# Row thresholds without an all-partition step, fp32 distances, adjacency on GpSimd and DMA transposes in a nearest-neighbour graph convolution

**Profile.** The page is one execution under the profiler, slowest core; times in us unless marked ns, Lnnn a source line. Parts: engine busy times, 40 slices in busy tenths (PEclk is TensorE's granted clock), DMA queues, the critical chain, the costliest instruction groups (busy, mean ns, idle before and its releaser), DMA issues.

```text
span 392.7 us, 4813 instructions
## 1 busy us (share of the span) xinstructions
PE 203.9 (52%) x1500; PEld 134.3 (34%) x1522; DVE 178.9 (46%) x918; ACT 148.7 (38%) x247; POOL 75.8 (19%) x118
## 2 busy tenths in 40 slices
PE   1848584310833492380963483249666530089950
PEld 1214172300613381330543373034244430049420
DVE  6489883403444390403444375031259830413655
ACT  1376574041630574041450661404247503026215
POOL 0022311122111102312111120231211302120203
PEclk9999577655876588685796588567959956579995
DMA  7002100000000300000000300000000000000005
GB/s 239 3 0 93 30 3 0 3 0 1 0 3 3 118 3 0 0 1 2 1 2 1 122 3 0 0 0 3 0 0 3 1 2 0 0 0 3 2 0 214
DMA packets 8311, 8.39 MB, mean 21 GB/s; under 512 B 1426, under 2 KB 6362, under 8 KB 8282
## 3 DMA queue, kind: packets, MB, share of 16 engines
q1 hardware_dynamic: 7562, 7.97, 6.0%
q10 hardware_dynamic: 720, 0.08, 0.1%
HBM read 4.77 MB, written 3.28 MB: 21 GB/s over the span
## 4 chain that ended last, share of the span: by engine, by line
issue 43%; DVE 28%; POOL 13%; PE 8%; ACT 6%; DVEq 2%; ACTq 0%; POOLq 0%
DVE cand L803 10%; PE po L404 4%; DVE top L821 4%; ACT junk L537 3%; DVE H L836 3%; DVE cwork L826 3%; POOL most L706 2%; POOL tr L678 2%; POOL tp L684 2%; POOL xp L672 2%; POOL xr L666 2%; DVEq L841 1%; POOL xn L690 1%; POOL H L697 1%; PE pg L304 1%
## 5 line engine op out<-in xcount | busy, mean ns | idle before, releaser
L803 DVE MAX8 cand<-key 128x8 f32<-128x64 f32 x512 | 79.9, 210 | 0.0
L537 ACT ACTIVATE junk<-H 128x1024 bf16<-128x1024 bf16 x32 | 33.7, 1052 | 105.3 <-POOL H L697 105.0
L821 DVE MAX8 top<-cand 128x8 f32<-128x128 f32 x32 | 9.1, 285 | 141.3 <-POOL most L706 126.5
L339 PE MATMUL pg<-lr 70*128 70x512 bf16 (+1 forms) x113 | 40.1, 480 | 49.9 <-ACT key L509 46.0
L404 PE MATMUL po<-HT,tp 128*128 128x512 bf16 x185 | 47.0, 417 | 33.3 <-issue 33.1
L369 PE MATMUL pt<-xp,H 128*128 128x128 bf16 (+1 forms) x768 | 63.7, 253 | 0.0
L369 PEld LDWEIGHTS pt<-xp,H 128*128 128x128 bf16 x768 | 59.7, 117 | 1.8 <-issue 1.6
L355 PE MATMUL pht<-ident_b,H 128*128 128x128 bf16 x256 | 24.6, 253 | 54.8 <-DVEq L847 52.8
L355 PEld LDWEIGHTS pht<-ident_b,H 128*128 128x128 bf16 x256 | 19.1, 113 | 69.4 <-DVEq L847 64.5
L404 PEld LDWEIGHTS po<-HT,tp 128*128 128x128 bf16 x192 | 20.1, 106 | 59.0 <-issue 41.4
L509 ACT ACTIVATE key<-pg 128x512 f32<-128x512 f32 x64 | 34.7, 587 | 8.4 <-PE pg L339 8.3
(11 more groups left out here) (103 smaller groups left out, 233.2 us busy)
## 6 DMA issues: line engine op xcount, KB each, us to landing
lr<-scratch SPq DMA_DIRECT2D x36, 64.0 KB
out<-xn SPq DMA_DIRECT2D x8, 256.0 KB, 2.1
scratch<-ep SPq DMA_DIRECT2D x3, 384.0 KB, 2.3
x_sb<-x SPq DMA_DIRECT2D x2, 512.0 KB, 3.4
x_sb<-x SPq DMA_DIRECT2D x1, 1024.0 KB, 6.1
cst<-const SPq DMA_DIRECT2D x1, 193.0 KB, 3.7
lr<-scratch SPq DMA_DIRECT2D x6, 6.0 KB
wT<-fc_wT ACTq DMA_DIRECT2D x1, 64.0 KB, 3.7
```

The source lines that it names most:

```text
L339: mm = pe.matmul(pg[:, h, :], lr[0:rows, b % 2, k, t * P:(t + 1) * P], lr[0:rows, b % 2, k + 1, cols], start=start, stop=not start)
L537: act.activation(junk[:, :], H[:, t % HS, :], ACT.Copy, accum_out=dv[:, b, t:t + 1]).then_inc(s["counted"], 1)
L803: ins = dve.max(cand[:, t % 2, c, :], key[:, t % KEYS, c * CHUNK:(c + 1) * CHUNK])
L821: found = signal(dve.max(top[:, r, :], src))
```

**Old kernel.**

| | us |
|---|---|
| measured, median of 3 | 396.51 (395.94 to 397.74) |
| span of the profiled execution | 392.7 |
| PE busy | 203.9 (52%) |
| DVE busy | 178.9 (46%) |
| ACT busy | 148.7 (38%) |
| POOL busy | 75.8 (19%) |

**Computes.**

```python
emb = jnp.einsum('bnc,ec->bne', x_flat, dist_w)
sq = jnp.sum(emb * emb, axis=-1)
d2 = sq[:, :, None] + sq[:, None, :] - 2.0 * jnp.einsum('bne,bme->bnm', emb, emb)
dist = jnp.sqrt(jnp.clip(d2, 0.0))
_, idx = jax.lax.top_k(-dist, 24)
knn_mask = jnp.zeros((B, N, N), bool).at[bi, ni, idx].set(True)
adj = (knn_mask & (dist <= 10.0)) | jnp.eye(N, dtype=bool)[None]
X_lin = x_flat @ fc_w.T + fc_b
Dv = jnp.clip(jnp.sum(adj_f, axis=2), EPS, None)
De = jnp.clip(jnp.sum(adj_f, axis=1), EPS, None)
S = (adj_f / De[:, None, :]) @ adj_f.transpose(0, 2, 1) / Dv[:, :, None]
out_flat = S @ X_lin + x_flat
...   # batch norm over images and pixels, then o * sigmoid(o)
x = x + ...
```

**Patch.**

- The row maximum over all partitions goes. ScalarE takes `Sign(thr - key)` over the tile with an accumulated sum; GpSimd clamps the sum, and a one-column matmul against ones adds it over the 128 rows into PSUM. VectorE copies that number to SBUF and reads it there. Tiles are released three behind instead of two.
- The comparison that makes `H` moves from VectorE to GpSimd. The diagonal is no longer written: the threshold is held below a row's own key by a noise bound.
- Distances are one fp32 matmul per half, of 64 rows (32 embedding rows, norms and ones), instead of two bf16 ones of 128 and 70 rows; the two halves use different partition halves. The pieces and their trip through DRAM go.
- The transposes of `H` and the copies out of PSUM become one DMA transpose per tile on SyncE's queue.
- The gather of an image is spread in pieces of 8 to 14 matmuls over steps of the next image, and the inverse row sums go through DRAM (the last image's over TensorE).
- Filler matmuls run on TensorE at the start; the last image's output is handled in three parts.

```diff
 @block.sync
+        def transpose(b, t):
+            k = b * TILES + t
+            if t == 0 and b > 1:
+                sp.wait_ge(s["o_ready"], 2 * (b - 1))
+            sp.wait_ge(s["h_ready"], k + 1)
+            sp.dma_start_transpose(HT[:, b % 2, :, t * P:(t + 1) * P], H[:, k % HS, :])\
+                .then_inc(ht_in[t], 16)
...
 @block.tensor
-                        for k, rows, start in ((LA, P, True), (LB, K_B, False)):
-                            mm = pe.matmul(pg[:, h, :], lr[0:rows, b % 2, k, t * P:(t + 1) * P],
-                                           lr[0:rows, b % 2, k + 1, cols], start=start, stop=not start)
+                    rows = slice(h * SECOND, (h + 1) * SECOND)
+                    pe.matmul(pg[:, h, :], left[rows, b % 2, t * P:(t + 1) * P], right[rows, b % 2, cols],
+                              start=True, stop=True).then_inc(s["filled"], 1)
-                for j in range(TILES):
-                    mm = pe.transpose(pht[:, j, :], H[:, t % HS, j * P:(j + 1) * P], ident_b[:, :])
-                mm.then_inc(s["ht_psum"], 1)
+            def flag(k):
+                pe.wait_ge(s["lowered"], k + 1)
+                if k >= FLAGS:
+                    pe.wait_ge(s["flag_read"], k - FLAGS + 1)
+                pe.matmul(flag_at(k), low[:, k % THRS:k % THRS + 1], cst[:, C_ONE:C_ONE + 1], start=True,
+                          stop=True).then_inc(s["flagged"], 1)
...
+            for b in range(B):
+                for t in range(TILES):
+                    k = b * TILES + t
+                    settled = RELEASE[k - 1] if k > 0 else []
+                    if b > 0 and t == LAG:
+                        for kk in settled:
+                            scatter(kk)
+                    if k + AHEAD < ALL:
+                        fill_key((k + AHEAD) // TILES, (k + AHEAD) % TILES)
+                    if not (b > 0 and t == LAG):
+                        for kk in settled:
+                            scatter(kk)
...
+                    if k > 0:
+                        flag(k - 1)
...
+                    if (b, t) in GATHER:
+                        gather(*GATHER[b, t])
+                    if k < LAG:
+                        keep_busy(3)
 @block.scalar
-                act.activation(junk[:, :], H[:, t % HS, :], ACT.Copy, accum_out=dv[:, b, t:t + 1]).then_inc(s["counted"], 1)
-                act.activation(HT[:, b % 2, :, t * P:(t + 1) * P], pht[:, :, :], ACT.Copy).then_inc(s["ht_copied"], 1)
+            def mark(k):
+                b, t = divmod(k, TILES)
+                act.wait_ge(s["limited"], k + 1)
+                if k >= SIGNS:
+                    act.wait_ge(s["signed"], k - SIGNS + 1)
+                act.activation(sign[:, k % SIGNS, :], key[:, k % KEYS, :], ACT.Sign, scale=-KEY_SCALE,
+                               bias=thr[:, k % THRS:k % THRS + 1], accum_out=cs[:, b, t:t + 1]).then_inc(s["signed"], 1)
 @block.gpsimd
-                pool.affine_select(out=blk, in_=blk, compare_op=ALU.not_equal, fill=1.0, base=0, pattern=[[-1, P]],
-                                   channel_multiplier=1).then_inc(s["eyed"], 1)
-                pool.wait_ge(s["counted"], k + 1)
-                pool.partition_all_reduce(most[:, t:t + 1], dv[:, b, t:t + 1], P, bass.bass_isa.ReduceOp.max)\
-                    .then_inc(s["flagged"], 1)
+            def adjacency(k):
+                b, t = divmod(k, TILES)
+                pool.wait_ge(s["limited"], k + 1)
+                if k >= HS:
+                    pool.wait_ge(s["h_used"], k - HS + 1)
+                    pool.wait_ge(ht_in[k % HS], 16 * (k // HS))
+                pool.tensor_scalar(H[:, k % HS, :], key[:, k % KEYS, :], thr[:, k % THRS:k % THRS + 1], None, ALU.is_ge)\
+                    .then_inc(s["clipped"], 1)
+                pool.wait_ge(s["signed"], k + 1)
+                if k >= THRS:
+                    pool.wait_ge(s["flagged"], k - THRS + 1)
+                pool.tensor_scalar(low[:, k % THRS:k % THRS + 1], cs[:, b, t:t + 1], float(FULL), -float(N), ALU.min,
+                                   ALU.max).then_inc(s["lowered"], 1)
 @block.vector
-                limited = signal(dve.tensor_scalar(thr[:, :], top[:, 2, 7:8], 0.0, LAST_IN, ALU.min, ALU.max))
+                dve.tensor_scalar(thr[:, k % THRS:k % THRS + 1], top[:, 2, 7:8], LAST_IN, noise[:, b, t:t + 1],
+                                  ALU.max, ALU.min).then_inc(s["limited"], 1)
+                for kk in RELEASE[k]:
+                    read_flag(kk)
                 ahead(10, CHUNKS)
-                dve.tensor_scalar(H[:, t % HS, :], key[:, t % KEYS, :], thr[:, :], None, ALU.is_ge).then_inc(s["masked"], 1)
+            def read_flag(k):
                 dve.wait_ge(s["flagged"], k + 1)
-                over = dve.value_load(most[0:1, t:t + 1].bitcast(mybir.dt.int32))
-                dve.sem_inc(s["checked"], 1)
-                with dve.If(over > OVER_BITS):
-                    pick(b, t)
+                dve.tensor_copy(least_at(k), flag_at(k)).then_inc(s["flag_read"], 1)
+            def release(k):
+                dve.wait_ge(s["flag_read"], k + 1)
+                dve.wait_ge(s["clipped"], k + 1)
+                under = dve.value_load(least_at(k).bitcast(I32))
+                with dve.If(under < UNDER_BITS):
+                    pick(k)
```

More of the change, by code:

```diff
@@ L35 @@
 TILES = N // P
+ALL = B * TILES
 HALF = N // 2
@@ L45 @@
 KEYS = 8
-HS = 8
-LAG = 2
-AHEAD = 6
+HS = TILES
+SIGNS = 2
+THRS = 4
+FLAGS = 4
+XBUFS = 3
+LAG = 3
+AHEAD = 4
+T_STEP = LAG + 1
+EMB_STEPS = {0: 1, 5: 2, 10: 3}
+X_STEPS = {3: [(1, 0)], 4: [(1, 1)], 8: [(2, 0)], 9: [(2, 1)], 18: [(3, 0), (3, 1)]}
 T_BLOCKS = HALF // (C + 1)
 T_BANKS = -(-TILES // T_BLOCKS)
[L51 to L56, removed]
+ROWS = E + 2
+SECOND = P // 2
 LAST_IN = -float(np.nextafter(np.float32(100), np.float32(200))) / 2
 FIRST_OUT = -float(np.nextafter(np.float32(-2 * LAST_IN), np.float32(200))) / 2
[L62 to L70, removed]
+FULL = N - 2 * NEAREST
+UNDER = P * FULL - 0.5
+UNDER_BITS = int(np.float32(UNDER).view(np.int32))
+KEY_SCALE = float(np.nextafter(np.float32(1), np.float32(0)))
+SELF_NOISE = 2.0 ** -11
+SELF_MOST = 49.0
+LOWEST = -3.0e38
+HIGHEST = -1.0e-20
+C_GROUP, C_IDENT, C_SQ, C_LR = 0, P, 2 * P, 3 * P
+C_ONE = C_LR + 4
+C_END = C_ONE + 1
 def constants():
@@ L76, in constants @@
     c[:, C_IDENT:C_IDENT + P] = np.eye(P)
[L77 to L82, removed]
+    c[:, C_ONE] = 1.0
+    for row in (0, SECOND):
+        for copy in (0, SECOND):
+            c[row:row + E, C_SQ + copy + E:C_SQ + copy + E + 2] = -0.5
+        c[row:row + E, C_LR] = c[row:row + E, C_LR + 2] = 1.0
+        c[row + E, C_LR + 1] = c[row + E + 1, C_LR] = 1.0
+        c[row + E, C_LR + 2] = c[row + E + 1, C_LR + 3] = 1.0
     return c
@@ new lines, in out_bank, with silus_before @@
+        def out_bank(b, i):
+            a, z = parts(b)[i]
+            return (pt if b == B - 1 else po)[:, i, 0:z - a]
+        SILUS = [(b, a, z) for b in range(B) for a, z in ([(0, HALF), (HALF, N)] if b == 0 else
+                                                          parts(b) if b == B - 1 else [(0, N)])]
+        SUMS = [(b, a, z) for b in range(B) for a, z in parts(b)]
+        def silus_before(b, z):
+            return 1 + [sb == b and sa < z <= sz for sb, sa, sz in SILUS].index(True)
@@ L250, in _ @@
[L250 to L256, removed]
-            for b in range(B):
[L258 to L262, removed]
@@ new lines, in transpose @@
+            def transpose(b, t):
[5 more added lines that the diff above has]
+                    .then_inc(ht_in[t], 16)
+            norms_out(0)
+            norms_in(0)
+            norms_out(1)
+            norms_in(1)
+            for b in range(B):
+                for t in range(TILES):
+                    transpose(b, t)
+                    if b > 0 and t == 0:
+                        inverse_in(b - 1)
+                    for step, image in EMB_STEPS.items():
+                        if image > 1 and b * TILES + t == step + 2 - LAG:
+                            norms_out(image)
+                        if image > 1 and b * TILES + t == step + 3 - LAG:
+                            norms_in(image)
+                    if t == TILES - 1 and b < B - 1:
+                        inverse_out(b)
@@ L265, in _ @@
+            for i, (b, a, z) in enumerate(SUMS):
+                sp.wait_ge(s["summed"], i + 1)
+                sp.dma_start(out[b, :, a:z], y[:, b, a:z]).then_inc(s["out_done"], 16)
+            sp.wait_ge(s["out_done"], 16 * len(SUMS))
         @block.tensor
@@ L358, in scatter, with bank_free, po_free, embed @@
-            def scatter(b, t):
+                pe.matmul(g_sums[k][:, B:B + z - a], group, gn_q[:, a:z], start=True, stop=True).then_inc(s["gvar"], 1)
+            def bank_free(p, h):
+                if p > 0:
+                    pe.wait_ge(s["drained"], 2 * (p - 1) + h + 1)
+            def po_free(item, h):
+                if po_pair[item] > 0:
```

(263 more changed lines are left out.)

711 lines of the change are left out of this document (254 added, 457 removed).

**Predicted.** The prediction took the tile loop through GpSimd's all-partition maximum as the bound. Without it, 180 us for 32 tiles, about 27 us of start and 36 us of end summed to 243 us, range 224 to 272 us.

**Effect.** The kernel now needs 46.2% less time.

The kernel after takes 212.62 us (median of 4 runs, 211.79 to 214.13) against 396.23 us before: a ratio of 0.538 (95% interval 0.534 to 0.541). The prediction of 243 us, 224 to 272 us, had the direction and missed the time: it lies 11 us under the range.

What follows compares the result with a forecast made beforehand.

Steps and rivals of the forecast that it cites:

- The loop over the all-partition maximum bounds the kernel; without it the loop goes slack and VectorE becomes the limit: Tile loop, about 55 to 350 us: VectorE waited 111 us for the maximum; with that removed, VectorE would be the limit.
- GpSimd spends some 6 us on issuing each maximum: GpSimd in the tile loop: 95 us spent issuing the maximum over all partitions, some 6 us each time.
- One cycle takes 16 us and passes two tiles, 8 us a tile: Tile loop before the change: one 16 us cycle was said to release two tiles, 8 us each.
- 5.6 us a tile after the change, taken 32 times: Tile loop after the change: 5.6 us a tile, 180 us for 32 tiles.
- near 6 us: TensorE without transposes, at its low clock: scatter, distances and gather, 48 matmuls of up to 0.42 us per image.
- VectorE needs 5.2 us a tile: VectorE per tile after the change: threshold 3.3 us, release about 1.1, scaling, outputs and statistics some 0.8; 5.2 us claimed.
- GpSimd near 3.5 us a tile: GpSimd's work per tile after the change, with the comparison moved there from VectorE: near 3.5 us.
- Start 27 us, end 36 us: Outside the loop: start shrinks to about 27 us without pieces and DRAM trips; last gather, statistics and stores near 36.
- The DMA transposes as the strongest way to a slower kernel, at over 11 us each: One queue, holding `H` and gather: 32 serial transposes take 352 us, kernel near 415 us; chance of slower 0.02.

**Why the direction was right and the time 11 us outside the range.**

The main cause of the outcome: GpSimd no longer changes between the all-partition reduction and ordinary tensor operations. In the kernel before each change cost 6 us on the way in and 7 us on the way out, 234 us of idle GpSimd in 36 changes, all but one of them inside the loop that releases the tiles. With the reduction alone taken out (the check of 127 of 128 rows left out with it), all else as before, the kernel took 216.5 us instead of 393.5 us, 177 us less, where the whole change won 184 us. With every reduction kept and only the ordinary operations moved to VectorE, it took 248.1 us. With the reduction put into the kernel after, GpSimd idled 430 us in 64 changes and the kernel took 639 us.

Point by point:

- *The loop over the all-partition maximum bounds the kernel; without it the loop goes slack and VectorE becomes the limit.* The first half was right: VectorE's wait for the maximum, 111 us, is gone. The second half was not: after the change GpSimd is busy 139 of the loop's 155 us, TensorE 133 and VectorE only 121, and the chain that ended last is 39% TensorE's, 28% GpSimd's and 9% VectorE's. VectorE sets the pace where the comparison stays on it (131 of 140 us busy in the kernel before without the reduction).
- *GpSimd spends some 6 us on issuing each maximum.* Half the mechanism. The 6 us are the change from ordinary operations to the reduction, not a price of the reduction, and they have a twin of 7 us behind it, ahead of the next ordinary operation. 18 of the 32 maxima had the 6 us ahead of them. The others, with only a diagonal or nothing since the last maximum, had no such stretch; the maximum itself takes 0.4 us. At each change, and nowhere between, the trace has two MODIFY_POOL_CONFIG instructions. The prediction looked at the waits that end at the reduction and not at those of the instructions behind it.
- *One cycle takes 16 us and passes two tiles, 8 us a tile.* Wrong. The loop took 316.2 us for 31 intervals, 10.2 us a tile; a cycle of 16 us with both changes in it passed one tile (thresholds at 178.2 and 194.3 us), and tiles without a change went by in 4 to 5 us. This didn't enter the sum.
- *5.6 us a tile after the change, taken 32 times.* This is the term that put the time outside the range: 180 us forecast, 155.1 us measured. 18.6 us of it are the tile (5.00 us, not 5.6), 5.6 us are one tile too many, for between 32 thresholds lie 31 intervals, and the rest is rounding. The tile rested on "near 6 us" of TensorE work without the transposes, at the clock of the trace before, and that was too high twice over. First, in the loop before, at a granted clock of 0.71, TensorE was busy 158.6 us, 22.8 us of them with transposes: 4.4 us a tile without them. The gather shows one reason: 185 matmuls of 0.417 us each would be 77 us, but they overlap and kept TensorE busy for 47.0 us, so 48 times 0.42 us per image is too much. Second, the low clock belonged to the waiting. With the reduction alone taken out, the unchanged matmuls ran at 0.98, 3.4 us a tile without the transposes; in the loop after, at 0.96 and with other matmuls added, TensorE had 4.3 us of work a tile; with the reduction and its waits put into the kernel after, the clock was 0.65. The 24 scatter matmuls of a tile kept TensorE busy 2.0 us in the mean before and 1.6 us after.
- *VectorE needs 5.2 us a tile.* Too high as well: after, it is busy 120.6 of 155 us, 3.9 us a tile; with the comparison still on it, in the kernel before without the reduction, 131 us for 31 tiles, and the loop ran at 4.5 us.
- *GpSimd near 3.5 us a tile.* Too low: 139 us, 4.5 us a tile. The comparison, named in the prediction at VectorE's 0.8 us and without a price on GpSimd, took 2.85 us there, more than twice the 1.19 us of the normalisation of the same size. This hid part of the gain: with the comparison back on VectorE the kernel took 204.0 us instead of 212.6 us.
- *Start 27 us, end 36 us.* 21.6 and 33.2 us, 8 us less together. With the 25 us of the loop that is the whole miss between 243 us and the span of 209.9 us.
- *The DMA transposes as the strongest way to a slower kernel, at over 11 us each.* They landed in 3.4 us (median of 32, the longest 6.5 us), and none of the longest waits of the loop ends at one; the 11 us stood in no row. In the kernel before without the reduction, DMA transposes in place of TensorE's were worth 5.8 us.

That the forecast came as near as it did is in part luck. Two loads were too high and GpSimd's was too low, and the 5.00 us of a tile are more than any one engine's busy time (4.5 us at most), which the prediction had no term for.

Where the rest of the change went: without the reduction, the kernel before takes 216.5 us, so all other parts together gave 3.9 us by the two times, or 6 us by the ratios, each to the kernel before timed beside it (0.553 and 0.538). In the two traces, the start gave 14 us (35.4 to 21.6 us up to the first threshold) and the end 6.5 us (39.7 to 33.2 us), but the loop grew by 15.5 us (139.6 to 155.1 us). Half of that is the comparison on GpSimd (155.1 against 147.4 us with it on VectorE). The other 7.8 us were not taken apart: the added reading of the flag, the finer mix of gathers and TensorE's further matmuls are candidates only.

**What to carry to other kernels.**

Look at GpSimd's timeline for idle stretches of 6 to 7 us "issue" on both sides of a reduction: here the price was in the change, so either give GpSimd one kind of work between two points of the loop, or take the rare kind off it. Price what comes after the removal of a big wait with TensorE at the clock of a busy stretch, not with the clock of the profile that had the wait in it, and from busy time, not from the mean duration of matmuls that overlap. Before an operation moves to a nearly idle engine, find its own duration there: the same shape with another operation can be off by more than two times.

**What the runs showed of the hardware that was not expected.**

- GpSimd's change costs 5.9 us into the reduction and 7.1 us back in the mean, each time, 13.0 us of a 16.5 us cycle when both fall in every tile. The instruction that writes the diagonal (AFFINE_SELECT) ran without a change both between reductions and right behind ordinary operations.
- A greater-or-equal comparison of 128x1024 fp32 into bf16 takes 2.85 us on GpSimd and 0.73 to 0.81 us on VectorE (means in four traces), while add and multiply on the same fp32 shape take 1.19 us on GpSimd. How much of the difference is the comparison and how much the bf16 output was not tried, but a cast of half that size to bf16 took only 0.61 us.
- One tile's two fp32 matmuls over 64 rows each, on different partition halves, took TensorE 1.06 us in the chain of waits after (four entries, two for each), its four bf16 matmuls over 128 and 70 rows 0.87 us in the kernel before without the reduction: fp32 with half the rows was no gain for TensorE.
